# A decoder's Top-64 attention: a new order on GpSimd, TensorE and ScalarE, and two of four lower masks written by ScalarE

### What does this kernel compute?

```python
def _L0_xattn_ref(query, key, value, Wq, Wk):
    B, S, D, H, K_TOP = (2, 512, 256, 16, 64)
    DH = D // H
    SCALE = DH ** (-0.5)
    q = _split_heads(jnp.einsum('bsd,ed->bse', query, Wq))
    k = _split_heads(jnp.einsum('bsd,ed->bse', key, Wk))
    v = _split_heads(value)
    scores = jnp.einsum('bhqa,bhka->bhqk', q, k) * SCALE      # 512 x 1024 a head
    soft = jax.nn.softmax(scores, axis=-1)
    vals, idx = jax.lax.top_k(soft, K_TOP)
    hard = jnp.zeros_like(soft).at[b_i, h_i, q_i, idx].set(vals)
    w = hard / (hard.sum(axis=-1, keepdims=True) + 1e-09)
    e = jnp.einsum('bhqk,bhka->bhqa', w, v)
```

### What was edited?

On POOL the above mask of tile 2 is written ahead of the lower mask of tile 0, and that of tile 3 ahead of the lower mask of tile 1. The lower masks of tiles 2 and 3 are written by ScalarE as Relu(-STEEP * x + bias) to the same bytes, behind the head's last sum and the shift row and ahead of the copies of tiles 2 and 3; VectorE makes the bias in one small operation (`b_steep`) behind the second `b_least`, after a wait for it. On PE the eight turns are spread 2, 2, 1, 3 over the four tiles in place of 2, 2, 2, 2, `b_back` comes behind the turns of tile 1, and the first two score products of the next head come behind all turns. On ScalarE the weights 5, 6 and 7 and the copies 0 and 1 come behind the third sum. The counts of the waits follow.

```diff
@@ -212,6 +212,7 @@
         b_npiv = b.take(2, TB)
         b_shift = b.take(2, TB, 4, dt=BF16)
         b_ext = b.take(2, TB, 12)
+        b_steep = b.take(2, 2)
         b_vh = b.take(2, CTB * V1)
         b_oT = w["projT"][:].rearrange("p a d -> p (a d)")
         b_skip = b.take(2, 2, 9)
@@ -600,7 +601,8 @@
 
                 n = 8 * j + kt
                 if kt == 0:
-                    pe.wait_ge(sem("b_unsel"), i * 20 + (5 * j + 4))
+                    pe.wait_ge(sem("b_unsel"), i * 12 + (3 * j + 2))
+                    pe.wait_ge(sem("b_lower"), i * 8 + (2 * j + 2))
                     pe.wait_ge(sem("b_shiftT"), i * 4 + (j + 1))
                 wait(pe, "b_probs", i * 32 + (n - 1))
                 ps = half(2, kt % 2)
@@ -636,15 +638,16 @@
                 one, two, three, nxt = back(i, j, 1), back(i, j, 2), back(i, j, 3), ahead(i, j)
                 one, two = one if picked else None, two if turned else None
                 for k in range(TB):
-                    if three and k == 2:
-                        b_back(*three)
                     if one:
                         b_below(*one, k)
                     if two:
-                        for kt in (2 * k, 2 * k + 1):
+                        for kt in ((0, 1), (2, 3), (4,), (5, 6, 7))[k]:
                             b_turn(*two, kt)
-                    if more and k % 2:
-                        b_scores(*nxt, k // 2)
+                    if three and k == 1:
+                        b_back(*three)
+                    if more and k == 3:
+                        b_scores(*nxt, 0)
+                        b_scores(*nxt, 1)
                 if one:
                     b_shifts(*one)
                 for k in range(2, TB):
@@ -1020,7 +1023,10 @@
             def b_copy(i, j, k):
 
                 act.wait_ge(sem("b_scores"), i * 16 + (4 * j + k + 1))
-                wait(act, "b_unsel", i * 20 + (5 * (j - 2) + k + 1))
+                if k < 2:
+                    wait(act, "b_unsel", i * 12 + (3 * (j - 2) + k + 1))
+                else:
+                    wait(act, "b_lower", i * 8 + (2 * (j - 2) + k - 1))
                 wait(act, "b_total", i * 16 + (4 * (j - 2) + k + 1))
                 nc.scalar.activation(b_x[:, j % 2 * 4 + k, :], wide[0][:], ACT.Copy).then_inc(sem("b_s_copied"), 1)
 
@@ -1048,6 +1054,13 @@
                     wait(act, "b_oT_ps", i * 4 + j)
                 nc.scalar.activation(b_probs(kt), half(2, kt % 2), ACT.Exp).then_inc(sem("b_probs"), 1)
 
+            def b_lower(i, j, k):
+
+                if k == 2:
+                    act.wait_ge(sem("b_steep"), i * 4 + (j + 1))
+                nc.scalar.activation(unsel_top[:, j % 2 * 4 + k, :], b_x[:, j % 2 * 4 + k, :], ACT.Relu, scale=-STEEP,
+                                     bias=b_steep[:, j % 2, k - 2:k - 1]).then_inc(sem("b_lower"), 1)
+
             def b_out_row(i, j):
 
                 act.wait_ge(sem("b_oT_ps"), i * 4 + (j + 1))
@@ -1067,22 +1080,30 @@
                 for k in range(TB):
                     if one:
                         b_sign(*one, k)
-                    if two:
+                    if two and k < 3:
                         b_weights(*two, 2 * k)
                     if three and k == 0:
                         b_out_row(*three)
                     if one and k >= 1:
                         b_total(*one, k - 1)
+                    if two and k < 2:
+                        b_weights(*two, 2 * k + 1)
+                for k in range(2):
                     if two:
-                        b_weights(*two, 2 * k + 1)
-                    if more and k >= 2:
-                        b_copy(*nxt, k - 2)
+                        b_weights(*two, 5 + k)
+                    if more:
+                        b_copy(*nxt, k)
+                if two:
+                    b_weights(*two, 7)
                 if one:
                     b_total(*one, 3)
                     b_shift_row(*one)
-                if more:
-                    b_copy(*nxt, 2)
-                    b_copy(*nxt, 3)
+                if one:
+                    b_lower(*one, 2)
+                    b_lower(*one, 3)
+                for k in range(2, TB):
+                    if more:
+                        b_copy(*nxt, k)
 
             for k in range(TB):
                 b_copy(0, 0, k)
@@ -1286,10 +1307,9 @@
                 b_above_of(head, 0)
                 b_above_of(head, 1)
                 b_values(head)
-                for k in range(TB):
+                for k in range(2):
+                    b_above_of(head, k + 2)
                     b_unsel_of(head, k)
-                    if k < 2:
-                        b_above_of(head, k + 2)
                 b_logged(head)
 
             for tt in range(T):
@@ -1557,10 +1577,13 @@
                     b_output(*three)
                 if one:
                     b_least(*one, 1)
+                    dve.wait_ge(sem("b_least"), one[0] * 16 + (4 * one[1] + 4))
+                    nc.vector.tensor_scalar(b_steep[:, one[1] % 2, :], b_ext[:, one[1] % 2, 2:4, 10], -STEEP, None,
+                                            ALU.mult).then_inc(sem("b_steep"), 1)
                 if now:
                     if more:
                         dve.wait_ge(sem("b_s_copied"), nxt[0] * 16 + (4 * nxt[1] + 1))
-                    wait(dve, "b_unsel", i * 20 + 5 * (j - 1))
+                    wait(dve, "b_unsel", i * 12 + 3 * (j - 1))
                     gate(1)
                     after(there)
                     turn = [0]
@@ -1589,7 +1612,8 @@
             for j in range(1, 3):
                 b_slot(HEADS // 4, j, now=False, picked=False, more=False)
             dve.wait_ge(sem("b_out"), HEADS)
-            dve.wait_ge(sem("b_unsel"), HEADS * (TB + 1))
+            dve.wait_ge(sem("b_unsel"), HEADS * 3)
+            dve.wait_ge(sem("b_lower"), HEADS * 2)
 
             log = b_log.rearrange("p (n a) -> p n a", a=12)
             same = b_same.rearrange("p (n a) -> p n a", a=9)
```

### What did one profiled run look like?

One profiled execution on the slowest core, in us unless ns is written; L12 is line 12 of the kernel. 1 busy time (PEld: TensorE's weight loads), 2 busy tenths in 40 slices (PEclk: granted clock), 3 DMA queues, 4 the chain that ended last, 5 costly groups with the idle time before them and its releaser, 6 DMA issues.

```text
span 1594.8 us, 21848 instructions
## 1 busy us (share of the span) xinstructions
PE 1266.1 (79%) x5229; PEld 538.2 (34%) x5296; DVE 1106.3 (69%) x5083; ACT 839.2 (53%) x1540; POOL 342.3 (21%) x343
## 2 busy tenths in 40 slices
PE   5796368897887888888887887888545799999987
PEld 2452012222222222223222232232213455555564
DVE  5545888787787787887887888874288645555545
ACT  4334456655655655655656666564112367774331
POOL 0400333333333333333333334333001000000000
PEclk9988569888898897896898888978668799999968
DMA  8012100000000000000000000000100211110001
GB/s 303 0 56 102 57 11 10 13 19 11 13 17 10 14 16 11 14 16 10 15 16 10 20 11 13 18 1 1 21 1 1 95 45 44 43 45 2 1 1 54
DMA packets 34506, 46.20 MB, mean 29 GB/s; under 512 B 5186, under 2 KB 27252, under 8 KB 33652
## 3 DMA queue, kind: packets, MB, share of 16 engines
q1 hardware_dynamic: 34420, 45.32, 8.6%
HBM read 36.39 MB, written 8.91 MB: 28 GB/s over the span
## 4 chain that ended last, share of the span: by engine, by line
PE 43%; DVE 37%; issue 8%; POOL 5%; ACT 4%; DMA 2%; SPq 1%; DVEq 0%; POOLq 0%; ACTq 0%; another core or an unknown queue 0%
DVE work L1452 10%; PE wide L491 5%; PE bank L798 5%; PE bank L620 4%; DVE work L1464 4%; DVE work L1511 4%; PE wide L567 4%; PE wide L586 4%; PE wide L484 3%; DVE work L1510 3%; PE wide L610 3%; PE wide L608 3%; POOL w_qkvT L1256 2%; PE wide L788 2%; DVE work L1501 2%
## 5 line engine op out<-in xcount | busy, mean ns | idle before, releaser
L1452 DVE MAX8 work<-work 128x8 f16<-128x64 f32 x2048 | 328.5, 241 | 8.5 <-ACT work L1025 8.5
L567 PE MATMUL wide<-work,w_conv2T 128*128 128x512 bf16 x510 | 182.9, 447 | 84.1 <-ACT work L1025 57.2
L1265 POOL TENSOR_SCALAR work<-work 128x1024 uint8<-128x1024 f32 x128 | 143.4, 1120 | 340.4 <-DVE work L1476 324.6
L1316 DVE COPY gate_out<-w_abs 128x1 f32<-128x1 f32 x320 | 48.1, 150 | 228.4 <-PE wide L586 140.8
L1256 POOL TENSOR_SCALAR w_qkvT<-work 128x1024 uint8<-128x1024 f32 x128 | 143.5, 1121 | 277.2 <-DVE work L1519 268.5
L1032 ACT ACTIVATE sq<-work 128x1024 bf16<-128x1024 f32 x128 | 146.4, 1144 | 99.7 <-DVE work L1519 99.6
L1025 ACT ACTIVATE work<-wide 128x1024 f32<-128x1024 f32 x128 | 130.5, 1020 | 121.8 <-PE wide L567 120.2
L586 PE MATMUL wide<-w_qkvT,halved 128*128 128x512 bf16 x227 | 90.5, 478 | 98.6 <-POOL w_qkvT L1256 95.7
L1464 DVE MAX8 work<-wide 128x8 f32<-128x1024 f32 x128 | 156.6, 1224 | 0.0
L1041 ACT ACTIVATE w_qkvT<-work 128x1024 bf16<-128x1024 f32 x128 | 146.7, 1146 | 0.0
L620 PE MATMUL bank<-yT,work 128*17 128x512 f32 x256 | 142.6, 709 | 0.0
(11 more groups left out here) (288 smaller groups left out, 1922.9 us busy)
## 6 DMA issues: line engine op xcount, KB each, us to landing
work<-bk_dram SPq DMA_DIRECT2D x64, 96.0 KB
bk_dram<-work SPq DMA_DIRECT2D x8, 384.0 KB, 5.7
w_conv2T<-bq_dram SPq DMA_DIRECT2D x64, 48.0 KB
work<-dq_dram SPq DMA_DIRECT2D x64, 48.0 KB
work<-dk_dram SPq DMA_DIRECT2D x64, 48.0 KB
vB<-in_ctxV SPq DMA_DIRECT2D x1, 2176.0 KB, 8.7
ctxT<-in_ctxT SPq DMA_DIRECT2D x1, 2048.0 KB, 17.8
work<-bk_dram SPq DMA_DIRECT2D x32, 64.0 KB
```

Source lines behind the costliest of these rows:

```text
L567: return nc.tensor.matmul(dst[:, 512 * hh:512 * hh + 512], b_q[:, j, k * P:(k + 1) * P], b_k[:, j, 512 * hh:512 * hh + 512], start=True, s ...
L1452: return nc.vector.max(b_cand[:, j % 2, :, blk * TB + k], runs[:, :, blk, :])
```

### How long did it take before?

| what | before |
|---|---|
| median of three | 1596.04 us |
| profiled execution, its time and span | 1596.57 us, 1594.8 us |
| mean granted TensorE clock, of full speed | 0.849 |
| busy PE, DVE, ACT, POOL (share of the span) | 79%, 69%, 53%, 21% |
| VectorE idle ahead of the gate of L1316, whole kernel, of it until PE L586 | 228.4 us, 140.8 us |
| POOL L1256 (above masks), 128 of them, mean | 1121 ns |
| POOL L1265 (lower masks), 128 of them, mean | 1120 ns |
| ACT L1041 (sum of exponents), 128 of them, mean | 1146 ns |

### What did the forecast say?

VectorE was taken to pace the Top-64 stage, TensorE where the clock is 1.2 GHz. Of 4.5 us a head that could go, 1.2 us was taken for 31 heads, 37 us: 1559 us, range 1528 to 1590.

### Did it help?

Run time went down by 3.2%.

The changed kernel takes 1544.12 us against 1595.59 us before, a ratio of 0.968 (0.966 to 0.971): 51.5 us less. The profiled execution of the changed kernel has a span of 1540.1 us.

What follows compares the result with a forecast made beforehand.

Steps and rivals of the forecast that it cites:

- POOL's mask writes slow two steps of VectorE: Top-64 stage: POOL's lower masks of tiles 2 and 3 slow VectorE's small and first network steps; about 1.6 us a head go.
- a structural part of 4.4 us: VectorE's waits before the third (1.14 us) and fourth next-8 (3.26 us); about 1.5 us stays, one PSUM pair serving both products.
- TensorE's new order: New PE order puts one turn instead of two ahead of the fourth product, shortening VectorE's wait for TensorE.
- The first copy ends about 1.4 us after VectorE could start the pivots: Next head's scores after all turns and ScalarE's fourth quarter ahead of the first copy make it end about 1.4 us late.
- The loop through TensorE and ScalarE: Top-64 stage: this loop comes out at about 27 us a head at full clock, against 28 to 29 before.
- The gain is 1.2 us a head: Top-64 stage: net gain taken as 1.2 us for 31 heads, 37 us, out of up to 4.5 us a head.
- The part of the clock: With the clock at 1.2 GHz in part of the stage, TensorE paces it and the gain is smaller; no separate size.
- The sum: Waits for TensorE and slow steps together could give 4.5 us a head, but not all goes; 1.2 us taken.
- The way to a slower kernel: Late first copy and ScalarE's masks cost 0.5 us a head more than the waits replaced: 1612 us; slower given 0.10.

### Why was the prediction right, and where its terms were off?

The kernel went from 1595.6 to 1544.1 us, where 1559 was forecast, within 1528 to 1590. The main cause: VectorE, which paces the Top-64 stage, was rid of two slow steps a head and of much of its wait for TensorE, and about half of that gain was taken back by a new wait for a late copy. With only the lower masks of tiles 2 and 3 moved to ScalarE the kernel took 1564.6 us; with POOL's earlier upper masks added to that, 1495.7 us, the largest single step (69 us); with the late scores and copies added too, 1530.1 us; the changed kernel, which also spreads the turns anew, takes 1544.1 us.

1. *POOL's mask writes slow two steps of VectorE, worth 1.6 us a head.* Right in mechanism and size. Before, the small step took 0.86 us and ended at 730.54 us, the first of POOL's two masks at about 730.5 (its start at 729.40 and 1.12 us); the network step took 1.14 us and ended at 731.86, the second mask at 731.73. Without the writes they take 0.15 and 0.29 us, and VectorE's busy time from first to last pivot is 45.6 us less, 1.47 us for each of 31 heads with the new bias operation (0.17 us) counted in. The block maxima, which ran beside the same kind of writes at 0.24 us each, did not change. With the two writes put back into a spare buffer the steps took 0.80 and 1.14 us again in the first head, where VectorE did not stand waiting. The Trainium skill says the same of the mechanism: "SBUF — State Buffer", section "SBUF: two separate sides", has VectorE and GpSimd contend for one pair of ports as an exclusive lock, held for a whole instruction, by VectorE operations in a two-port mode or with two SBUF inputs (the latter only against a GpSimd instruction that reads SBUF, as the mask writes do). The trace agrees: both victims end within 0.15 us of the end of one of POOL's writes.

2. *The upper mask of tile 2 comes earlier, and all but a structural part of 4.4 us of waiting for TensorE goes.* Right in kind, over-sized. The wait before the third next-8 went from 1.14 us to none, that before the fourth from 3.26 to 1.13 us, and 0.68 us appeared before the first. The 3.26 us were read from one head, in which TensorE made the fourth product at a granted clock of 0.50, after it had stood idle for 1.55 us until the late upper mask was there; in heads of the kernel before where that product was made at full clock the wait is 1.29 us. So at full clock the earlier mask saves 1.3 us of waiting (1.14 + 1.29 - 1.13), and the rest of the 4.4 us was the lower clock in that place. That went too: in all kernels with POOL's new order the wait was 1.13 us in nearly every head, and in the two with the old order it varied between 1.29 and 3.41 us. Between the first and the last head's pivots VectorE's waits for TensorE fell from 124.4 to 57.9 us, 2.1 us a head, where 4.4 - 1.5 = 2.9 us was forecast. The prediction also credited TensorE's new order with a share. That was wrong: with the masks on ScalarE and POOL's new order, and two turns still ahead of the fourth product, the wait was the same 1.13 us.

3. *The first copy ends about 1.4 us after VectorE could start the pivots.* Right in kind, under-sized: VectorE waited 2.34 us for it in a typical head and 70.9 us in the stage. Adding the late scores and copies to a kernel without them cost 34 us.

4. *The loop through TensorE and ScalarE comes out at about 27 us a head at full clock, against 28 to 29 before.* It held: the median distance from one head's pivots to the next one's was 28.5 us before and is 27.2 us now. It also behaved as a loop. With the first copy alone put early in the changed kernel, the wait before the pivots vanished, a wait of 2.03 us for the fourth copy appeared at the head's start, and the time fell by only 17 us, to 1527.2 us.

5. *The gain is 1.2 us a head, since the lower clock takes part of it.* The size is that of the median head; on average the stage lost 1.53 us a head (29.2 to 27.7). The part of the clock is the mis-sized term. The kernel before had heads far above its usual 28 us, three of them over 34 us; the changed kernel has none above 30.8. In the head of the kernel before from which the prediction read its waits, the clock was 0.50 while TensorE made the fourth product, for which VectorE waits (724.0 to 726.8 us); in a usual head of the changed kernel it was 1.00 up to the pivots and fell behind them (0.60 from 702 to 704 us), while VectorE was in its network. So the lower clock cost the paced engine less after the change, and the heads that it had slowed gained more than the others, not less (the longest went from 34.7 to 30.8 us). That the earlier masks moved it there is suggested by the two kernels that differ in POOL's order alone (waits of 1.29 to 3.41 us before the fourth next-8 with the old order, 1.13 us with the new one); what sets the clock was not tried. The stage gives 47.4 of the 54.7 us between the two profiled executions; the other 7 us lie outside it and are not explained.

6. *Left unsaid: the two savings are not additive.* The sum set 1.6 us of slow steps beside the new wait and treated them as separate. They fill the same 2.3 us. With the orders alone and all four lower masks still on POOL the kernel took 1557.4 us and the slow steps were gone from all heads but the first and the last, because VectorE stood waiting while POOL wrote. With POOL's two writes put back beside the changed kernel it took 1552.1 us, some 8 us more, at the edge of what the intervals separate. So of the 51.5 us the moved masks account for 8 to 13, given the rest of the change. That the sum came out near the measured time is in part luck: a saving taken too large in item 2 and one counted twice here stood against a copy wait taken too small and a loss to the clock that did not come.

The way to a slower kernel, the late copy and ScalarE's extra passes costing more than they replace, did not come about, though the late copy did cost about half of the possible gain. The two passes (2.17 us a head) ran behind the head's last sum while VectorE was in its network, and with them and POOL's order the stage was at its fastest.

### What carries over to other kernels?

When an instruction is several times its usual length in one place only, look at what the engine beside it runs and when that ends; moving that work to an engine with slack, or into a stretch where the victim waits anyway, removes the same cost once, and not twice. Do the parts of a change to the order of several engines one by one: here the new order on GpSimd and the moved masks were worth 95.6 us (1591.3 to 1495.7 us), and the new orders on TensorE and ScalarE gave back 48 of them. Before a wait is taken from one head as typical, look at the granted clock in that place and at the same wait in other heads: the one read here was 3.26 us, and between 1.29 and 3.41 in its neighbours. A wait that vanishes at one gate while the time hardly moves has gone round a loop: follow the next head's copies, not this head's.

### What was not expected of the hardware?

- POOL's upper-mask writes, 1.12 us each (1124 ns on average), run beside VectorE's block maxima with no effect on them (241 ns before and after); the two writes beside the 128x4 f32 step and the first 128x256 f16 step made them 901 ns on average and 1.14 us, against 155 ns and 0.28 us. Which engine's neighbour it is matters less than which instruction it meets.
- ScalarE wrote the lower mask, 128x1024 f32 to bytes with Relu, in 1135 ns on average, POOL in 1124: the move costs no longer pass.
- The mean granted clock of the stage does not follow its length: 0.91 at 26.3 us a head, 0.90 at 27.7, but 0.86 at 27.4 (with the late copy alone, and with the first copy early) and 0.85 at 29.2. What it costs depends on where it falls: in the kernel before, the wait of VectorE for the fourth product was 1.29 us where TensorE made it at full clock (a granted clock of 1.00 from 957 to 965 us) and 3.26 us where it made it at 0.50 (724.0 to 726.8 us).
